# Pauses for GpSimd inside a group's gathers, in two passes of a graph network on one Trainium2 core

## What was changed

In both passes GpSimd gets further waits between the gathers of one group. In the tensor pass, ahead of the fifth gather (j = 4), it waits that TensorE has summed the group before. In the attention pass, ahead of the fifth gather, it waits that TensorE has the scores of the group before, and ahead of the eighth (j = 7) that TensorE has turned the ends of the group before. Each wait is followed by an increment of a new semaphore that nothing waits for. No other engine's program is touched.

```diff
+        paced = sem("paced")                       # tensor pass
...
                         for j in range(J):
+                            if j == J // 2:
+                                pool.wait_ge(summed[(u - 1) % U], START + t + (1 if u else 0))
+                                pool.sem_inc(paced, 1)
                             pool.indirect_dma_start(
...
+        paced = sem("paced")                       # attention pass
...
                         for j in range(J):
+                            if j == J // 2:
+                                pool.wait_ge(scored[(u - 1) % U], START + t + (1 if u else 0))
+                                pool.sem_inc(paced, 1)
+                            if j == J - 1:
+                                pool.wait_ge(ends_turned, START + t * U + u)
+                                pool.sem_inc(paced, 1)
                             pool.indirect_dma_start(
```

## The program it belongs to

```python
# layer 1: tensor product of the source's row with the edge's 9 numbers, summed by target
summand = _tensor_product(x[src], edge_attr_9, [w0, w1, w2, w3, w4])
out = segment_sum(summand, dst) / sqrt(10.0)
# layer 2: attention over each target's edges, four heads
att = leaky_relu(sum(concat([h[src], h[dst], e], -1) * a, -1), 0.2)
m   = max(segment_max(att, dst), 0.0)
ex  = exp(att - m[dst])
out = segment_sum(ex / denom[dst] * h[src], dst)
```

## Where the time went without the edit

| | us |
|---|---|
| median of 3 runs (lowest, highest) | 7077.33 (7072.11, 7092.28) |
| the profiled execution | 7111.25 |
| its span, first to last instruction | 7109.5 |
| GpSimd busy in it | 3801.2 (53%) |
| TensorE busy in it | 4408.2 (62%) |

### Profiler output for the unedited kernel

How to read it: one execution, slowest core, us unless ns; L and a number is a source line. 1 busy time by engine, 2 the same in 40 slices (tenths; PEclk the granted TensorE clock), 3 DMA queues, 4 the chain that set the end, 5 groups by cost and what they waited for, 6 DMA issues and landing times. The chain is left out here.

```text
span 7109.5 us, 95059 instructions
## 1 busy us (share of the span) xinstructions
PE 4408.2 (62%) x26265; PEld 3527.4 (50%) x26265; DVE 2824.2 (40%) x8881; ACT 2273.2 (32%) x5530; POOL 3801.2 (53%) x3904
## 2 busy tenths in 40 slices
PE   3488883566676666664555555555555555548876
PEld 2265552455565555554454444445444544435555
DVE  7875444233333333324333333333333333441114
ACT  3344442111111112123444444444444444320003
POOL 0466644666665666563555555555555545446654
PEclk6699995788788888777556555555565555669888
DMA  1233332211111112112222222222222222144442
GB/s 46 74 126 135 136 122 67 49 47 47 47 48 46 47 47 48 46 46 49 56 55 57 54 57 55 57 58 57 56 56 55 59 54 57 43 128 141 144 133 84
DMA packets 357095, 495.29 MB, mean 70 GB/s; under 512 B 198005, under 2 KB 256838, under 8 KB 345798
## 3 DMA queue, kind: packets, MB, share of 16 engines
q0 software_dynamic: 122368, 254.08, 14.3%
q1 hardware_dynamic: 232046, 237.13, 10.9%
q10 hardware_dynamic: 2400, 0.57, 0.0%
HBM read 400.97 MB, written 90.25 MB: 69 GB/s over the span
## 5 line engine op out<-in xcount | busy, mean ns | idle before, releaser
L3513 POOL DMA_INDIRECT rows_l<-table,idx_l x1568 | 1480.9, 944 | 1402.2 <-issue 1040.0
L3023 POOL DMA_INDIRECT rows_l<-table,idx_l x1344 | 1270.4, 945 | 845.3 <-issue 667.5
L1654 POOL DMA_INDIRECT rows_l<-table,row_idx x896 | 932.4, 1041 | 527.0 <-issue 249.8
L3790 PE MATMUL banks_l<-wrow_l,hot_l 128*128 128x136 f32 x3136 | 774.7, 423 | 223.0 <-ACT hot_l L3874 165.3
L3790 PEld LDWEIGHTS banks_l<-wrow_l,hot_l 128*128 128x128 f32 x3136 | 704.9, 319 | 313.8 <-issue 177.8
L3243 PEld LDWEIGHTS ps_l<-hoty_l,rows_l 128*128 128x128 f32 x2688 | 425.3, 203 | 369.4 <-issue 360.4
L3749 PE MATMUL bank_s_l<-w_edge,eT_l 128*128 128x8 f32 x1568 | 323.2, 335 | 453.5 <-issue 241.0
L3243 PE MATMUL ps_l<-hoty_l,rows_l 128*128 128x144 f32 x2688 | 471.8, 303 | 201.4 <-issue 190.0
L3749 PEld LDWEIGHTS bank_s_l<-w_edge,eT_l 128*128 128x128 f32 x1568 | 309.1, 293 | 466.4 <-issue 396.0
L3913 ACT COPY sums_l<-banks_l 128x136 f32<-128x136 f32 x196 | 53.3, 272 | 1420.2 <-DMA rows_l<-table,idx_l 791.4
L3854 ACT ACTIVATE apart_l<-iota,rel_s_l 128x128 bf16<-128x128 f32 x1568 | 497.3, 387 | 11.6 <-remote 1.6
(11 more groups left out here) (604 smaller groups left out, 7748.5 us busy)
## 6 DMA issues: line engine op xcount, KB each, us to landing
eT_l<-in_edges_laid SPq DMA_DIRECT2D x196, 256.0 KB
rows_l<-table,idx_l POOLq DMA_INDIRECT x2912
counts_table<-x_nodes SPq DMA_DIRECT2D x22, 1568.0 KB
x_nodes<-counts_table SPq DMA_DIRECT2D x22, 1568.0 KB
counts_table<-h_nodes SPq DMA_DIRECT2D x21, 1568.0 KB
h_nodes<-counts_table SPq DMA_DIRECT2D x21, 1568.0 KB
rows_l<-table,row_idx POOLq DMA_INDIRECT x896
table<-h_nodes SPq DMA_DIRECT2D x21, 448.0 KB
```

The source lines that it names most:

```text
L1654: pool.indirect_dma_start(out=rows[:, slot, j, :], out_offset=None, in_=table, in_offset=bass.IndirectOffsetOnAxis(ap=what[:, j:j + 1], ax ...
L3023: pool.indirect_dma_start(out=rows[:, u, j, :], out_offset=None, in_=table, in_offset=bass.IndirectOffsetOnAxis(ap=idx[:, u, j:j + 1], axi ...
L3513: pool.indirect_dma_start(out=rows[:, u, j, :], out_offset=None, in_=table, in_offset=bass.IndirectOffsetOnAxis(ap=idx[:, u, j:j + 1], axi ...
L3790: last = nc.tensor.matmul(p_sum[:, 0:WROW], hot[:, s, j, :], wrow[:, s, j, :], start=(j == 0), stop=(j == J - 1))
```

## Forecast, written ahead of the run

The attention pass was taken as serial, gather trains holding TensorE's posts until landing; 14.53 to 13.0 us over 196 groups saves 300, tensor pass 0, so 7111 becomes 6811, less 34 for the median, written 6780 us; range 6430 to 7170.

## On the chip

Change in run time: -7.0%.

| | before | after |
|---|---|---|
| median (us) | 7084.81 | 6603.4 (6569.94 to 6620.3) |
| ratio, 95% interval | | 0.9303 (0.9269 to 0.9336) |
| attention pass, us a group | 14.53 | (5693.4 - 3291.7) / 196 = 12.25 |
| tensor pass, us a group | 12.45 | (3208.7 - 1131.7) / 168 = 12.36 |
| all else in the profiled execution, us | 7111.25 - 2848.1 - 2092.3 = 2170.9 | 6608.43 - 2401.7 - 2077.0 = 2129.7 |

The median before is that of the three runs shown with the prediction and one more. The change is faster by 7%. Of the 503 us between the two profiled executions the attention pass gives 446, the tensor pass 15; the rest lies outside both, 24 of it in the 53 us between the last gather of the attention pass and the gather of the stage after it.

What follows compares the result with a forecast made beforehand.

Steps and rivals of the forecast that it cites:

- The serial period: Attention pass before the change: train 8.74, landing 2.80, then 3.39 to the next score sum, in sum 14.93 us a group.
- held (b): Attention pass: scores held to the landing at 8.58, then a train eight long; if carries pass, it repeats every 12.35 us.
- the trains of five and three: Attention pass: five gathers released by an ends post, three by a score post, in each period.
- (b) with the carries held one time in four to one in two: Attention pass: carries sometimes wait for the landing, one period of 17.7 us; average period 13.1 to 13.7 us.
- at 4.3 us ... one in three is held: Attention pass, ends 4.3 us into a train: scan waits ended at the post 102 times, at a landing 49 times.
- The mix: Attention pass: held and unheld scores mixed in halves to two thirds, 12.9 to 13.3 us, taken as 13.0; gain 300 us.
- The tensor pass: Its period was to stay at 12.45 us a group, with 11.6 (gain 140 us) to 12.97 (loss 87) as ends.
- The sum: Whole kernel: 7111 - 300 - 0 = 6811; median 34 below the profiled run, so 6777, written as 6780 us.
- Holds nearly vanish: Rival, attention pass: scores and ends mostly pass, 10.8 us a group, gain 731, 6346 us; chance 0.17.
- Each train holds its post: Rival, attention pass: scores wait for five gathers to land, ends for three; period 14.66 us, 7102 us; chance 0.16.
- The carries held: Rival, attention pass: carries held in the train of five, 17.1 us a group; 7180 at half, 7580 at all; chance 0.17.
- shifting gathers changes nothing: Whole kernel, by the skill's rule: gathers cannot hold TensorE's posts, 7077 us; given a part of the 0.16 rival.

Runs made afterwards that it cites:

- e1: The changed kernel with the tensor pass's wait taken out, both attention waits kept: 6625.32 us, ratio 0.934.
- e13: The changed kernel with each attention group's eight gathers replaced by eight plain transfers of the same size: 6147.9 us, ratio 0.8651.
- e8: The changed kernel with twelve tiny matmuls more a group on TensorE, ahead of the turn of the carries: 6952.11 us, ratio 0.9753.
- e9: The changed kernel with twelve tiny matmuls more a group ahead of the first half of the row sum, meant as control: 6720.7 us, ratio 0.9449.
- e10: The changed kernel with a GpSimd pause ahead of the fifth gather, the scores wait only ahead of the sixth, no ends wait: 6932.37 us, ratio 0.9718.
- e3: The changed kernel without the wait for the scores ahead of the fifth gather, the ends wait kept: 6774.55 us, ratio 0.9546.
- e7: The changed kernel with the fifth gather waiting for the carries of the group before instead of the scores, no ends wait: 7041.63 us, ratio 0.9907.
- e5: The changed kernel with both attention waits replaced by GpSimd's own pause, two memsets ahead of the fifth gather: 7032.18 us, ratio 0.9884.
- e12: The changed kernel with two memsets on VectorE ahead of the gating of the carries, so carries come later: 6696.7 us, ratio 0.9386.

## Looking back

### Why the prediction was right, and where it was not

- **The serial period** (train, landing, 3.39, wake) and the place of the gain: right. The attention pass went from 14.53 to 12.25.
- **The loop.** The case "held (b)" had found it: scores held to the landing, three gathers, the eighth and the next four without a break, the carries 3.1 us into the train; "if they pass ... this repeats every 12.35". They pass, every time, at 12.25; the trains of five and three that it starts with hardly formed. That they pass was luck as far as the reasoning goes: they come at 4.0 and not at 3.1, since the 1.61 counts from the ends taken, and from their post it is 2.63 (VectorE ends other work first); at that age the prediction's own reading held one in three.
- **The step that failed** is the term after that: "(b) with the carries held one time in four to one in two", which made 13.1 to 13.7 and, mixed with (a), 13.0. It measured as none held (no wait of the lifts in the profile after), so the pass gained 446 instead of 300 us. Behind it stands the reading of the earlier trace rows: "at 4.3 us ... one in three is held" was taken for a chance that grows with age. It was no chance: those held stood behind 16 or more matmuls. In the changed kernel the carries stand behind 12, and none of 20 that can be counted was held; the scores stand behind 28, and 193 of 194 were. The mix is also added up a little high: from 13.1 to 13.7 and 12.33 it gives 12.7 to 13.2, not 12.9 to 13.3; 13.0 lies in both.
- **The tensor pass** at no change: right, 12.45 to 12.36, and e1 has the same without the wait.
- **The sum.** 6777 less the 146 that the attention pass gave more, 15 of the tensor pass and 41 outside both is 6575; the median lies 5 below the profiled execution instead of 34, and that makes 6604. The 41 were in no term; 24 lie between the pass's last gather and the next stage's first one.
- **Rivals.** Holds nearly vanish (10.8): no, one post is held in every group; e13 has none at 9.71, but with transfers that are issued faster, too. Each train holds its post (14.66): no, the wait for the ends stopped GpSimd in four groups. The carries held (17.1): not here, only in e8, e9 (in part) and e10, at 13.82, 12.58 and 13.70. That shifting gathers changes nothing, by the Trainium skill's rule ("SBUF — State Buffer", section "Who interferes with whom") that a DMA never contends with a compute engine, would have given 7077; the gathers measured 6603, while the plain transfers of e13 agree with it. No run shows whether the hold is contention at a port.

### What to carry to other kernels

Where one engine's posts come late, look at which wait ends at a transfer that the instruction does not need, and then at what that engine did since the transfers began: a share ("one in three") can be two cases that a second count parts, as here. If a stall can't be removed, let the rest of the loop run ahead of it: here the next train starts at the very post that is held, so that only one post of the loop is late, and its wait runs beside the gathers. Shifting the same wait by one post (e3, e7) or replacing it by a pause of 2.60 us (e5) lost a third to seven eighths of the gain.

### What the hardware showed that was not expected

- A post of TensorE during a train of gathers is held or not by how much TensorE has begun since the train's first gather, more than by the time since: behind 18 matmuls or more nearly all are held, behind 15 or fewer nearly none (the table at e3), and twelve matmuls of 0.04 us each in a gap cost up to 350 us. The border is not sharp (e7, e8, e10 and e12 have exceptions), so the number stands in for something that was not seen; matmuls and their weight loads were not told apart either.
- With enough matmuls behind held posts, TensorE itself is slowed (e8: turns 0.7 us apart from the 46th to 53rd matmul on). Which queue or store fills, the runs do not tell, nor whether at the start of a hold the matmul itself or only its post is late: the Trainium skill ("Perfetto Trace Analysis", section "Tensor Engine Instruction (MATMUL, LD_WEIGHTS)") says that a matmul's end in a profile is estimated from its size, and that the post follows when PSUM has acknowledged the write; no run here parts the two. Each timed run comes with a span and a granted clock, so none ran without being recorded; whether the recording of TensorE's instructions takes part in the holds is not tested.
- Eight plain transfers of the same size hold nothing.
- The faster pass runs at the lower clock: the view by stretches gives a granted clock of 0.50 of full speed, the level of 1.2 GHz, as the mean of the attention pass after, and 0.58 before. The columns are the stretch, its length, busy time (and instructions) of PE, PEld, DVE, ACT and POOL, the granted clock, the DMA share and GB/s:

```profile
3292.00:5694.00 2402.00, 1742.89 (x9347) 1461.23 (x9347) 1125.65 (x4298) 1250.53 (x3126) 1481.68 (x1568) 0.50 0.28 67
```

```profile
3331.00:6180.00 2849.00, 1575.08 (x9236) 1361.82 (x9236) 1096.24 (x4237) 1236.30 (x3107) 1480.51 (x1568) 0.58 0.24 56
```
